# Routed experts on every token or on the 129 chosen ones: an expert-choice layer in fp32 on 8 cores

### Which function is being tuned?

```python
x = x + _L0_attn_ref(_layernorm(x)) + _L0_ffn_ref(_layernorm(x))      # layer 0: 16-head softmax attention, gated FFN
xn = _layernorm(x)                                                      # layer 1:
# attention: 16 heads, features of 16, normed; score = (q.k)^2 / 16, causal, y = num / (den + eps), then Wo
capacity = max(1, int(Sz * CAP_FACTOR / E) + 1)                         # 512 tokens, 8 experts: 129
scores = jax.nn.softmax(jnp.einsum('bsd,ed->bse', xn, router_w), axis=-1)
gate_vals, sel_idx = jax.lax.top_k(jnp.swapaxes(scores, 1, 2), capacity)
tokens = xn[b_idx, sel_idx]                                             # each expert takes its 129 best tokens
h = jax.nn.gelu(jnp.einsum('becd,edh->bech', tokens, w1) + b1, approximate=False)   # 128 -> 512
y = jnp.einsum('bech,ehd->becd', h, w2) + b2                            # 512 -> 128
out = jnp.zeros_like(xn).at[b_idx, sel_idx].add(y * gate_vals[..., None])
```

### What does the change do?

In layer 1 an expert is computed only on its 129 tokens. The choice, made in one run of steps on VectorE, is turned into marks and running counts by small matmuls; from the counts VectorE makes one-hot matrices G (token by slot, three lots of experts), and TensorE gathers the tokens by matmuls with G. The experts are plain fp32 matmuls of 129 columns on whole weights, all loaded ahead. The places and the gates go through DRAM to all partitions, VectorE makes a gated one-hot matrix GO for each expert, and a matmul with it adds the expert's result into the tokens, in the bank that attention's projection also adds to. The 129th slot of all experts is handled together at the end. The experts stand behind attention instead of between its steps. The scores are plain fp32 with a head's 32 rows of TensorE each, for two heads a step, and the parts, their splits, the padded queries and their copies fall away.

```diff
--- before.py
+++ after.py
+        W1F = sb("W1F", [P, E, HID])
+        W2F = sb("W2F", [P, E, HID])
...
-        def split_expert(pool, e):
-
-            k, slot = e % 2, e % EARLY
-            pool.wait_ge(w_in[k], 32 * (e // 2 + 1))
-            nc.gpsimd.tensor_scalar(W1H[:, slot, :], W1R[:, k, :], 1.0, 1.0, ALU.mult, ALU.mult)
-            nc.gpsimd.tensor_scalar(W2H[:, slot, :], W2R[:, k, :], 1.0, 1.0, ALU.mult, ALU.mult).then_inc(w_high, 1)
-            pool.wait_ge(w_high, e + 1)
-            nc.gpsimd.tensor_tensor(W1L[:, slot, :], W1R[:, k, :], W1H[:, slot, :].bitcast(F32), ALU.subtract)
-            nc.gpsimd.tensor_tensor(W2L[:, slot, :], W2R[:, k, :], W2H[:, slot, :].bitcast(F32),
-                                    ALU.subtract).then_inc(w_split, 1)
...
             for n in range(PAIRS):
-                if n < EARLY:
-                    split_expert(pool, n)
...
+            for e in range(E):
+                sp.dma_start(GT[:, e, :], gate_dram[e:e + 1, :].broadcast_to([P, S])).then_inc(gates_in, 16)
+            sp.wait_ge(places_copied, 1)
+            sp.dma_start(place_dram, PLACES[:]).then_inc(places_stored, 16)
+            sp.wait_ge(places_stored, 16)
+            for e in range(E):
+                if e >= POS_RING:
+                    sp.wait_ge(go_ready, e - POS_RING + 1)
+                sp.dma_start(POS[:, e % POS_RING, :], place_dram[e:e + 1, :].broadcast_to([P, S])).then_inc(
+                    pos_in[e % POS_RING], 16)
             for half in range(2):
-                sp.wait_ge(summed_out, half + 1)
...
             def scores(k):
 
-                g, t, pair = unit(k)
-                if k == 0:
-                    pe.wait_ge(feats_split, 1)
-                    pe.wait_ge(first_queries, 1)
-                elif k == 1:
-                    pe.wait_ge(feats_split, 2)
...
-                    pe.wait_ge(q_in[g % 2], 16 * HPG * ((g + 1) // 2))
-                for i in range(2):
-                    if k:
-                        pe.wait_ge(sq_done, 2 * k - 1 + i)
-                    for part, first in ((KL, True), (KH, False)):
-                        last = nc.tensor.matmul(PS[:, 2 + i, 0:S - P * t], part[:, g, cols(t)],
-                                                QP[:, g % 2, 2 * pair + i, P * t:S], start=first, stop=not first)
-                    last.then_inc(sc1_ready, 1)
+                g, c, pair = unit(k)
+                if k % PER_GROUP == 0:
+                    pe.wait_ge(feats_out, 2 * g + 2)
+                if k >= 2:
+                    pe.wait_ge(sq_done, k - 1)
+                a = 0
+                for t in SPANS[c]:
+                    for i in range(2):
+                        h = 2 * pair + i
+                        rows = slice(SLOT * h, SLOT * (h + 1))
+                        last = nc.tensor.matmul(PS[:, h, a:a + S - P * t], KF[rows, g, cols(t)], QF[rows, g, P * t:S],
+                                                start=True, stop=True)
+                    a += S - P * t
+                last.then_inc(sc1_ready, 1)
...
+            def turn_marks():
+
+                pe.wait_ge(taken, MARKED)
+                pe.wait_ge(feats_out, 2 * GROUPS)
+                for t in range(TILES):
+                    last = nc.tensor.transpose(PS[:, 6, t * E:(t + 1) * E], LEFT[:, cols(t)], ident[0:E, 0:E])
...
+
...
+            def gather(q):
+
...
+                pe.wait_ge(g_ready, q + 1)
+                for t in range(TILES):
+                    for part in (XSL, XSH):
+                        last = nc.tensor.matmul(PS[:, LOT_BANKS[q], 0:(b - a) * WIDE], part[:, t, :],
+                                                G[:, t, a:b, :].rearrange("p e c -> p (e c)"),
+                                                start=(t == 0 and part is XSL), stop=(t == TILES - 1 and part is XSH))
+                last.then_inc(xt_ready, 1)
+
+            def hidden(e):
+
+                if e == 0:
+                    pe.wait_ge(w_in, 32 * E)
+                pe.wait_ge(xt_copied, max(LOT_OF[e] + 1, min(e, 1) * 2))
+                if e >= 2:
+                    pe.wait_ge(gelu_done, HT * (e - 1))
+                for j in range(HT):
+                    last = nc.tensor.matmul(PS[:, 2 * (e % 2) + j // 2, j % 2 * WIDE:j % 2 * WIDE + CAPACITY],
+                                            W1F[:, e, cols(j)], XT[:, e, 0:CAPACITY], start=True, stop=True)
+                    if j % 2:
+                        last.then_inc(h_ready, 1)
+
+            def expert_out(e):
+                if e == 0:
+                    pe.wait_ge(nd_copied, GROUPS)
                 else:
-                    pe.wait_ge(pj_copied, n + 1)
-                slot = e % EARLY
-                split_product(nc, PS[:, n % 2, :], (W1H[:, slot, cols(j)], W1L[:, slot, cols(j)]),
-                              (XH2[:], XL2[:])).then_inc(h_ready, 1)
-
...
-            def piece(k):
-                e, i = divmod(k, PIECES)
-                if e == E - 2 and 0 < i < PIECES - 1:
-                    i += 1 if i % 2 else -1
-                if i % 2:
-                    expert_out(e, i // 2)
-                elif e + 1 < E:
-                    hidden(e + 1, i // 2)
...
+            def turn_expert(e):
+                pe.wait_ge(y_copied, e + 1)
+                if e:
+                    pe.wait_ge(ys_copied, e)
+                else:
+                    pe.wait_ge(places_copied, 1)
+                nc.tensor.transpose(PS[:, 6, 0:P], YTA[:, e, 0:P], ident[:]).then_inc(ye_turned, 1)
+
+            def scatter(e):
+                if e == 0:
+                    pe.wait_ge(xt_copied, 3)
+                pe.wait_ge(ys_copied, e + 1)
+                pe.wait_ge(go_ready, e + 1)
+                for t in range(TILES):
+                    last = nc.tensor.matmul(PS[:, 7, cols(t)], GO[:, e % GO_RING, cols(t)], YS[:, e % 2, :],
+                                            start=(e == 0 and t == 0), stop=False, skip_group_check=True)
+                last.then_inc(scattered, 1)
...
-            for k in range(STEPS):
+            turn_features(0)
+            turn_features(1)
+            for k in range(UNITS1):
                 g, i = divmod(k, PER_GROUP)
                 scores(k)
-                if g >= 2 and i == 3:
...
+                if g and i in (0, 1):
+                    outputs(g - 1, i)
+                if g + 1 < GROUPS and i in (0, 2):
+                    turn_features(2 * g + 2 + i // 2)
+                if g and i in (3, 4):
+                    outputs(g - 1, i - 1)
+                if g >= 2 and i == 2:
                     turn_outputs(g - 2)
-                piece(k)
...
+                if (g, i) == (GROUPS - 1, 3):
+                    turn_marks()
+                if (g, i) == (GROUPS - 1, 5):
+                    count_marks()
+            outputs(GROUPS - 1, 0)
+            turn_places()
+            outputs(GROUPS - 1, 1)
+            gather(0)
+            turn_outputs(GROUPS - 2)
+            outputs(GROUPS - 1, 2)
+            gather(1)
+            hidden(0)
+            outputs(GROUPS - 1, 3)
+            gather(2)
+            for e in range(E):
+                if e + 1 < E:
+                    hidden(e + 1)
+                if e == 0:
+                    turn_outputs(GROUPS - 1)
+                else:
+                    turn_expert(e - 1)
+                expert_out(e)
...
+                if e:
+                    scatter(e - 1)
...
             def square(k):
-                g, t, pair = unit(k)
...
                     act.wait_ge(nd_ready, g - 1)
-                for i in range(2):
-                    act.wait_ge(sc1_ready, 2 * k + i + 1)
-                    nc.scalar.activation(A[g % 2][:, 2 * pair + i, at[t]:at[t + 1]], PS[:, 2 + i, 0:S - P * t],
-                                         ACT.Square, scale=FEAT ** -0.5).then_inc(sq_done, 1)
+                act.wait_ge(sc1_ready, k + 1)
+                w = span_width(c)
+                nc.scalar.activation(A[g % 2][:, 2 * pair:2 * pair + 2, at[SPANS[c][0]]:at[SPANS[c][0]] + w],
+                                     PS[:, 2 * pair:2 * pair + 2, 0:w], ACT.Square,
+                                     scale=FEAT ** -0.5).then_inc(sq_done, 1)
...
+            def gelu(e):
+                for j in range(HT):
+                    if j % 2 == 0:
+                        act.wait_ge(h_ready, 2 * e + j // 2 + 1)
+                    if j == 0 and e >= 2:
+                        act.wait_ge(y_ready, e - 1)
+                    n = HT * e + j
+                    nc.scalar.activation(HG[:, e % 2, j, 0:CAPACITY],
+                                         PS[:, 2 * (e % 2) + j // 2, j % 2 * WIDE:j % 2 * WIDE + CAPACITY], ACT.Gelu,
+                                         bias=CONST[:, B10 + n:B10 + n + 1]).then_inc(gelu_done, 1)
+
+            def copy_expert(e):
+                act.wait_ge(y_ready, e + 1)
+                nc.scalar.activation(YTA[:, e, 0:CAPACITY], PS[:, 4, 0:CAPACITY], ACT.Identity,
```

(263 more changed lines are left out.)

485 lines of the change are left out of this document (129 added, 356 removed).

### What does the profiler show before the change?

How to read it: one execution, slowest core, us unless ns; L and a number is a source line. 1 busy time by engine, 2 the same in 40 slices (tenths; PEclk the granted TensorE clock), 3 DMA queues, 4 the chain that set the end, 5 groups by cost and what they waited for, 6 DMA issues and landing times.

```text
span 245.8 us, 4498 instructions; the slowest of 8 cores (244.1 to 245.8 us)
## 1 busy us (share of the span) xinstructions
PE 224.0 (91%) x1674; PEld 146.4 (60%) x1674; DVE 189.1 (77%) x319; ACT 148.6 (60%) x334; POOL 110.9 (45%) x120
## 2 busy tenths in 40 slices
PE   7779999799999999999999877969999999997795
PEld 7457654546455464746567654757576675655585
DVE  2687775948676766868648799889979899589993
ACT  2758665666668494868571894966558485623420
POOL 6350661240601010101011759794987959776542
PEclk9889999999999999999999999997999999999999
DMA  6940022030110000000000000011031200253101
GB/s 162 327 166 0 3 89 85 1 88 0 54 34 3 0 0 4 1 3 0 3 0 4 0 0 0 3 44 43 0 107 24 85 0 4 37 183 96 30 0 43
DMA packets 5652, 10.61 MB, mean 43 GB/s; under 512 B 888, under 2 KB 1400, under 8 KB 5632
## 3 DMA queue, kind: packets, MB, share of 16 engines
q1 hardware_dynamic: 5632, 10.34, 14.3%
HBM read 9.27 MB, written 0.28 MB: 39 GB/s over the span
## 4 chain that ended last, share of the span: by engine, by line
PE 53%; DVE 25%; issue 9%; ACT 5%; DMA 5%; POOL 1%; SPq 0%; DVEq 0%; ACTq 0%; POOLq 0%
PE PS L408 9%; PE PS L973 7%; DVE NMAX L667 5%; PE PS L62 5%; PE PS L63 5%; PE PS L64 5%; PE PS L383 5%; PE PS L367 4%; PE PS L987 3%; DVE PT L673 3%; DVE HL L68 3%; DMA WRAW<-w_qkv 3%; DMA GT<-gate_scratch 2%; PE PS L394 2%; DVE QP L1216 2%
## 5 line engine op out<-in xcount | busy, mean ns | idle before, releaser
L564 ACT ACTIVATE PR<-PS,NMAX 128x512 f32<-128x512 f32 x64 | 43.4, 684 | 32.7 <-DVE NMAX L667 32.7
L334 POOL TENSOR_SCALAR RB<-RINV 128x512 f32<-128x512 f32 x8 | 4.9, 617 | 77.3 <-DVE RINV L681 77.3
L667 DVE TENSOR_REDUCE NMAX<-PS 128x2 f32<-128x1024 f32 x32 | 38.9, 1218 | 0.6 <-PE PS L367 0.2
L68 DVE TENSOR_TENSOR HL<-HB,HH 128x512 fp32r<-128x512 f32 x32 | 32.5, 1019 | 6.9 <-POOL HH L1406 6.6
L1151 ACT ACTIVATE HB<-PS,CONST 128x512 f32<-128x512 f32 x32 | 22.0, 692 | 19.3 <-PE PS L64 17.0
L1137 ACT ACTIVATE A<-PS 128x512 f32<-128x512 f32 (+3 forms) x64 | 24.6, 439 | 14.5 <-PE PS L973 14.5
L673 DVE COPY PT<-PS 128x512 f32<-128x512 f32 x32 | 21.9, 684 | 14.9 <-PE PS L383 14.9
L383 PEld LDWEIGHTS PS<-ident,PR 64*128 64x128 f32 x512 | 18.6, 139 | 20.8 <-issue 19.5
L367 PE MATMUL PS<-QK 64*128 64x512 f32 x192 | 30.2, 418 | 0.0
L408 PE MATMUL PS<-PT,V 128*64 128x512 f32 x112 | 29.8, 615 | 0.3 <-DVE X L756 0.3
L1433 POOL TENSOR_TENSOR A<-A,causal 128x512 f32<-128x512 f32 x16 | 25.0, 1564 | 7.8 <-ACT A L1137 7.8
(11 more groups left out here) (224 smaller groups left out, 482.9 us busy)
## 6 DMA issues: line engine op xcount, KB each, us to landing
W1R<-w SPq DMA_DIRECT2D x8, 256.0 KB, 2.7
W2R<-w SPq DMA_DIRECT2D x8, 256.0 KB, 3.0
GT<-gate_scratch SPq DMA_DIRECT2D x8, 256.0 KB, 4.0
WRAW<-w_qkv SPq DMA_DIRECT2D x3, 512.0 KB, 6.5
QP<-QT SPq DMA_DIRECT2D x12, 64.0 KB, 2.0
WO<-w_o SPq DMA_DIRECT2D x1, 512.0 KB, 8.8
X<-x SPq DMA_DIRECT2D x1, 256.0 KB, 3.4
RAW<-w_qk SPq DMA_DIRECT2D x1, 256.0 KB, 9.2
```

The lines of the kernel that those rows point to most:

```text
L68: return nc.vector.tensor_tensor(lo, src, hi.bitcast(F32), ALU.subtract)
L564: last = nc.scalar.activation(PR[:, c % 2, s, :], PS[:, 2 * (c % 2) + s, :], ACT.Exp, bias=NMAX[:, c % 2, s:s + 1], accum_out=RSUM[:, c // ...
L667: nc.vector.tensor_reduce(NMAX[:, c % 2, :], PS[:, b:b + 2, :], AX.X, ALU.max, negate=True).then_inc(max_ready, 1)
```

### How long did it take before?

| | |
|---|---|
| median of 3 runs | 249.62 us (248.57 to 257.53) |
| the profiled execution | 247.62 us, span of its slowest core 245.8 us |
| TensorE matmul busy | 224.0 us (91%), 1674 instructions |
| VectorE busy | 189.1 us (77%) |
| ScalarE busy | 148.6 us (60%) |
| GpSimd busy | 110.9 us (45%) |
| chain that ended last | TensorE 53%, VectorE 25%, issue 9%, ScalarE 5%, DMA 5% |
| layer 1 | from about 134 us (first product of its projections) to the end |

### What was predicted before the run?

Layer 1 was taken as bound by TensorE. From 134.7 us, terms of 13, 38, 7, 26 and 5 us end the span at about 224 us, the time 2 us above; forecast 227 us, between 217 and 239 us.

### Faster or slower?

Change in run time: +2.2%.

The changed kernel takes 255.44 us (median of 4 runs, 254.25 to 267.88); the kernel before takes 249.64 us beside it. The ratio is 1.0218, 95% interval 1.0143 to 1.0292: slower by about 2%, where 227 us was forecast.

What follows compares the result with a forecast made beforehand.

Steps and rivals of the forecast that it cites:

- Experts on 129 tokens cost about 3 us each instead of 5.6: Layer 1, TensorE: an expert falls from about 5.6 us to about 3 us, eight from 45 us to 24 us.
- the sum: Layer 1's terms added from the first projection at 134.7 us, eight experts at 3.2 us among them; span ends about 224 us.
- Scores in plain fp32 row tiles take about what the fp32r pairs took: Layer 1 scores: a step of two heads takes 1.06 us before, about 0.99 us in plain fp32 row tiles; little gain.
- Four groups of attention at 9.5 us, 38 us: Layer 1 attention: four groups of scores and outputs at about 9.5 us, ScalarE's squares nearly binding, 38 us in all.
- The norms and features term: Start of layer 1, from the first projection at 134.7 us: projections, norms and features take 13 us.
- The choice of tokens ends in time: VectorE, layer 1: 35 steps of about 0.7 us, 25 us, finish before the last group's marks are wanted at about 175 us.
- The rival that was named: Layer 1: choice ends late, one-hots and places follow in series, experts are 6 us chains at lower clock; about 255 us; slower 0.05.

Runs made afterwards that it cites:

- the padding: The changed kernel with 4 whole-array transposes of the identity ahead of the score products of each of the 24 steps, pause left as it was: 263.77 us, ratio to before 1.0572.

### Why was the prediction wrong?

The main cause of the measured time is TensorE's clock in the scores of layer 1. With the row-tiled score products 27 of 48 core runs had the long span, on the traced cores because they run nearly all of that stretch at 1.2 GHz, and the time is the slowest core's. With the same number of matmul steps made over all 128 rows the kernel took 232.59 us instead of 255.44: 22.9 us, which is more than the change loses.

- **Experts on 129 tokens cost about 3 us each instead of 5.6: right.** An expert takes 2.8 us on the chain (three times 0.89 and a transpose of 0.11), a little under the 3.2 us that the sum had.
- **Scores in plain fp32 row tiles take about what the fp32r pairs took: right at the full clock alone.** A step took 1.06 us at 2.4 GHz, as before the change, and 2.01 us at 1.2 GHz.
- **Four groups of attention at 9.5 us, 38 us: the step that failed.** The sum took the full clock for granted there. On the slowest core the time from the first score to the start of the last group's outputs is 151.6 to 213.1 us, 61.5 us, with 16 to 18 us for a group at half clock. On a core that got the clock back after the first group it is 41.9 us (150.7 to 192.6), with 9.5 to 10.6 us for a group at the full clock. The 23.5 us above the term are most of the 29 us by which the slowest span, 252.9 us, passed the 224 us of the sum.
- **The pause was not seen.** The norms and features term was 13 us and measured 16 to 17 us, with TensorE idle for 5.3 us of it; the pieces of experts that used to stand there were gone. With whole-array scores, filling the pause with transposes was worth 2.2 us (232.59 to 230.42). Filling it under row-tiled scores left 251.84 us: a core that went into the scores at the full clock still lost it 7 us later. So the pause is not needed for the loss. That it makes the loss more frequent (27 of 48 core runs with it, 12 of 32 without) is suggested and not shown by so few runs.
- **The choice of tokens ends in time: right.** It ended 7 us before the marks were taken on a core at the full clock (181 and 189 us) and 15 us before on the slowest, later than the 170 us at which most of it was done, as its last steps wait for attention.
- **The rival that was named,** a choice that ends late and experts as chains of 6 us each, with a lower clock in the gaps, gave 255 us. That this is the measured time is a coincidence, as its mechanism did not happen: the choice was in time, and the experts took 2.8 us each at the full clock. The low clock was in a stretch where TensorE was busy, 9.5 to 10 of every 10 us.
- **Plain fp32 by itself is not at fault.** With plain fp32 over all 128 rows, a step took 1.72 us, more time on TensorE, and the kernel took 244.24 us, 11.2 us less than with row tiles, with every core of the profiled run at the full clock from 160 us on.

The Trainium skill's page "TensorE: Matmul & The Clock Gate", section "Part 3: Packing small matmuls — row/col tiling", has row tiles run side by side. The traces agree: a step of two heads in plain fp32 takes 1.06 us in row tiles and 1.72 us over the whole array. The same page of the Trainium skill, in "Part 1: The HAM clock gate", has the clock follow how busy TensorE has been. The busy time in the records does not tell the two levels apart here: 9.52 of 10 us at 0.50 on one core, 9.52 at 1.00 on another, same program, same stretch.

Apart from the clock, the forecast of the rest of the change comes out: with whole-array fp32r scores the kernel took 232.59 us, with the range at 217 to 239. That kernel sums the four heads of a group, so it is a measure of time only; whole-array scores that keep the heads apart need padded queries, as the kernel before had, and their price on top of 232.59 us was not tried. It stays open, too, whether the 32 rows of a product or two tiles side by side lose the clock, and whether they would in fp32r; no run parts them. Row tiles as such do not always lose it: layer 0 of the same kernel makes its scores of fp32r products over 64 rows, two side by side, and runs at 1.00 from 40 to 130 us. The runs with whole-array scores were also made on another chip than those with the filled pause and the padding; the kernel before took 249.57 us beside the one set and 249.49 beside the other.

### What carries over to other kernels?

When a change replaces whole-array matmuls by 32-row tiles, or takes away work that filled TensorE's pauses, price the stretch at both clock levels, and look at the granted clock per core and per stretch before looking at waits. A kernel on eight cores ends with its slowest: 21 of 48 core runs had most of the forecast gain, and no run of the kernel showed any of it. More time on TensorE can make a kernel faster: 0.66 us more for a score step of 512 columns, over the whole array, took 11 us off this one.

### What did the runs show of the hardware?

- A stretch of row-tiled score products stayed at half clock for about 55 us (162 to 218 us) with TensorE busy 9.5 to 10 of every 10 us, while other cores of the same chip ran it at the full clock. Five cores of that run had the clock back at 156 to 158 us and lost it again by 161 us.
- Four whole-array transposes in every step of that stretch brought the clock back only after 24 to 50 us of scores (from 150 us to between 174 and 200 us); whole-array score products brought it back within 10 us on all eight cores and kept it from 160 to 188 us.
- At half clock the score step took about twice as long (2.01 for 1.06 us), and ScalarE behind it got less done: it was busy 5.28 of 10 us from 170 to 180 us at half and 7.12 at full clock.
